# Attention steps of two heads on 32-row tiles, and the experts' three products in one PSUM bank

## The chip, the core and the metric

The kernel runs on one core of a Trainium2 chip, in one launch. The metric is the device time in microseconds (us), the median of several runs. The core's engines run side by side, each through its own list of instructions in order, and wait for each other on semaphores: TensorE (PE: matrix products, with weight loads shown apart as PEld), VectorE (DVE), ScalarE (ACT), GpSimd (POOL), and SyncE (SP), which issues most transfers. Products go to PSUM, which has eight banks of 128 partitions x 512 f32; DVE and ACT take them out.

## The reference, cut to what matters

Sixteen samples of 512 tokens x 128 channels go through two layers. In each, a mixer's output is multiplied by a gate that a mixture of experts computes, and is added to the sample. Layer 0's mixer is a recurrence with decay; layer 1's is attention with 16 heads of 8 channels.

```python
xn = _layernorm(x)
s = _L0_attn_ref(xn, ...)              # recurrence with decay over 512 tokens
x = x + s * _silu(_L0_ffn_ref(xn, ...))    # top 2 of 8 experts, 128 -> 256 -> 128
xn = _layernorm(x)
s = _L1_attn_ref(xn, ...)              # below
x = x + s * _silu(_L1_ffn_ref(xn, ...))    # top 2 of 8 experts, and a shared one
# _L1_attn_ref
scores = norm * jnp.einsum('hbqk,hbnk->hbqn', Q, K)   # 16 heads of 8 channels, 512 x 512
attn = jax.nn.softmax(scores, axis=-1)
heads = jnp.einsum('hbqn,hbnv->hbqv', attn, V)
```

## The kernel before

The work is cut into steps `(sample, layer, kind, ...)`. `due_times` gives each a due time for an even and an odd sample, from constants found by tuning (`PERIOD`, `UNIT_EVERY`, `GATE_AFTER` and so on); a sample comes every `PERIOD` on that scale. All steps of all samples are sorted once per engine by due time plus an offset per engine and kind (`LATER`), and each engine runs its list in that order. So steps of several samples and of both layers lie between each other, and each engine goes through them in a fixed order.

The eight banks are `mix` and `attn` (all small products of layer 0 and of layer 1), `h`, `g` and `y` (the experts), `s` and `st` (scores), and `pv`. Each is one 128x512 bank with two semaphores, `filled` and `emptied`; `fills` says which bank a step fills, and before PE fills a bank, `room` waits until the content before has been taken out.

**Attention.** Four heads make a group; a sample has four groups. `stack` makes for a group `qs`, and from the keys' product `keys` makes `ks`, with four ACT instructions (L1046), one a head, of 32 rows x 512 each: head j has rows 32j to 32j+31 of its own copy and the other rows stay zero, so that a product over all 128 rows is that head's scores. A step `smax` is one head and one tile of 128 queries: one product of 128x512 into bank `s` (L887), and a maximum over it on DVE (L1445). When a group's 16 maxima are there, `mrow` turns them and SP copies them into rows 24 and 25 of each 32 rows of `qs`, so that the next product is the score less the maximum. A step `soft` is one head and one tile of 128 keys: one product into bank `st` (L902), and an exponential on ACT into `probs` (L1063), a ring of ten tiles. `pv` multiplies eight such tiles by the values (16 products of 128x32, L916). A sample has 64 `smax` and 64 `soft`. The due time of a `soft` lies just before that of an `smax` of the next group, so on PE a `soft` and an `smax` mostly stand one behind the other.

**Experts.** Rows of two samples are sorted by expert and worked on in pairs of blocks of 128 rows: twelve pairs and four units of the shared expert per two samples and both layers, 28 units, so 224 in all. A unit is `up` (products into bank `h`, L728; tanh on ACT, L984; a product on DVE, L1329, which empties `h`), `gate` (products into bank `g`, L728; a product on DVE, L1337, which empties `g`), and `down` (products into bank `y`, L747). Two units' `down` share one content of `y`, which `yout` copies out on ACT (L992). Loads of expert weights go through a ring of four slots on SP.

Of the kernel before, what the change touches and what calls it, by code (L numbers as in the profile page):

```python
# [54 lines left out]
PRING = 10  # L55
# [20 lines left out]
PERIOD = 150.23  # L76
MIX_START = 0.87
MIX_EVERY = 5.92
DECAYS_BEFORE = 6.54
CROSS_BEFORE = 8.47  # L80
FINISH_AFTER = -0.17
UNIT_START = -34.02
UNIT_EVERY = 10.7
GATE_AFTER = 3.13
DOWN_AFTER = 9.35
XT_BEFORE = 4.54
WEIGHTS_BEFORE = 16.23
GATHER_AFTER = 6.79
COMBINE_AFTER = 10.63
YOUT_AFTER = -0.21  # L90
NORM0_AT = 23.93
NORMT_AFTER = 4.21
ROUTE_AFTER = 1.57
RANK_AFTER = 4.52
SCATTER_AFTER = 12.02
FETCH_AFTER = 2.44
LAYER1_AFTER = 20.48
NORM1_AFTER = 3.02
ROUTE1_AFTER = 3.47
QK_EVERY = 3.72  # L100
SOFT_AFTER = 16.36
STACK_BEFORE = 7.93
PV_AFTER = 3.83
MROW_AFTER = 3.83
HEADS_AFTER = 2.59
LAST_AFTER = 6.24
SCATTER_EVERY = 2.81
GATHER_EVERY = 1.89
NORM0_GAP = 10.98
MIX0_EARLY = 2.6  # L110
MIX0_STEP = -0.05
UNITS0_EARLY = -1.68
SOFT0_EARLY = -0.5
UNITS15_EARLY = 6.45
SOFT15_EARLY = -37.9
ROUTE15_EARLY = -4.04
NORMX_AFTER = 1.04
WEIGH_AFTER = 1.35
PLACE_AFTER = 2.79
YN_AFTER = 1.7  # L120
KEYS_EVERY = 0.38
FETCH_BEFORE = 25.67
# [99 lines left out]
def attention(d, start):  # L222

    every = PERIOD / (NG * HG * NT)
    for g in range(NG):
        for i in range(HG * NT):
            at = start + every * (HG * NT * g + i)
            soft_at = at + every * HG * NT + SOFT_AFTER
            d[1, "smax", HG * g + i // NT, i % NT] = at
            d[1, "soft", HG * g + i % HG, i // HG] = soft_at  # L230
            if i % (2 * HG) == 2 * HG - 1:
                d[1, "pv", g, i // (2 * HG)] = soft_at + PV_AFTER
        d[1, "stack", AQ, g] = max(start + every * HG * NT * g - STACK_BEFORE, d[1, "qk", AK] + 0.1)
        d[1, "stack", AK, g] = max(start + every * HG * NT * g - STACK_BEFORE / 2, d[1, "qk", AK] + 0.2)
        for j in range(HG):
            d[1, "keys", g, j] = d[1, "stack", AK, g] + abs(KEYS_EVERY) * j
# [12 lines left out]
MIXED = ("mixin", "lora", "decay", "proj", "value", "diag", "pair", "level", "cross128", "cross256", "cross512", "wkvsum", "wkv", "yn", "wkvT",  # L249
         "finish", "decays")  # L250
PLACED_IN = ("route", "weigh", "place", "rank", "scatter", "fetch")
EXPERTS = ("weights", "xT", "up", "gate", "down", "yout", "shared")


def due(step):

    n, layer, kind = step[:3]
    at = DUE[n % DUO][step[1:]]
    if n == 0 and layer == 0:
        if kind in MIXED:  # L260
# [3 lines left out]
    elif n == 0 and kind in ("stack", "keys", "smax", "mrow", "soft", "pv", "headsT"):  # L264
        at -= SOFT0_EARLY
    elif n >= B - DUO and layer == 1:
        if kind in EXPERTS + ("gather", "combine", "mixed"):
            at -= UNITS15_EARLY
        elif kind in PLACED_IN:
            at -= ROUTE15_EARLY  # L270
        elif n == B - 1 and kind in ("stack", "keys", "smax", "mrow", "soft", "pv", "headsT", "outT"):
            at -= SOFT15_EARLY * (at - PERIOD) / PERIOD
        elif kind == "finish":
            at -= UNITS15_EARLY
    return PERIOD * n + at


def fills(step):

    n, layer, kind, *which = step  # L280
    if kind in ("up", "gate"):
        return [HB if kind == "up" else GB]
    if kind == "down":
        p = pair_of(layer, which[0])
        return [YB] if p is None or p % 2 == 0 else []
    if kind in ("smax", "soft"):

        if n == 0 and kind == "smax" and which[0] < HG and which[1] % 2:
            return [TB]
        if n == B - 1 and kind == "soft" and which[0] % 2:  # L290
            return [SB if which[0] >= NH - HG else MISC[0]]
        return [SB if kind == "smax" else TB]
    if kind == "pv":
        return [VB] if which[1] == 0 else []
    if kind in ("keep", "load", "mixed", "norm", "decays", "weights", "yout", "shared", "scatter", "fetch", "gather", "combine", "normx", "weigh", "place", "yn", "keys"):
        return []
    return [MISC[layer]] * (2 if kind in ("mixin", "decay") else 1)
# [31 lines left out]
def quad_fill(n, layer, m):  # L329

    return fill((n, layer, "down", 2 * m + FT * layer), YB)
# [1278 lines left out]
```

## Time and profile before

| | |
|---|---|
| median of three runs | 2727.41 us (2727.06 to 2733.49) |
| span of the profiled execution, the time that the trace covers | 2756.3 us |
| span less median | 28.9 us |
| busy, share of the span | PE 84%, DVE 58%, ACT 49%, POOL 45% |
| mean granted clock of TensorE | 0.946 of full speed |

PE's busy time counts matmuls as they are modelled, from start to end, though the next one starts before the end of the last; so rows of one matmul are longer than the pace at which they follow each other. "Idle before" in a row is the time in which the engine did nothing before such instructions, and what released it. Times in the timeline are counted from the start of the span.

### The profile page before, as it was taken

The page shows a single profiled execution, that of the slowest core. Times are in us where ns is not written, and L with a number is a line of the kernel's source. Part 1 is how long each engine was busy: PE and PEld are TensorE (multiplying, and loading weights), DVE is VectorE, ACT ScalarE, POOL GpSimd, SP SyncE. Part 2 cuts the span into 40 slices and gives each one's busy share as a digit, 9 for nine tenths or more (in the row PEclk, how much of TensorE's full clock was granted, in tenths as well). Part 3 has the DMA queues.
Part 4 walks back from the last instruction along what each step waited for, and adds up shares of the span by engine and source line. Part 5 has one row for each costly group of instructions (what it writes and reads, how often), then busy time and mean ns, then how long its engine had stood idle before and what let it go on. Part 6 is the DMA issues. An engine that isn't in the chain of part 4 may idle for free. (4 is left out here: it accounts for less than half of the span.)

```text
span 2756.3 us, 50388 instructions
## 1 busy us (share of the span) xinstructions
PE 2327.5 (84%) x16602; PEld 1579.5 (57%) x16602; DVE 1609.7 (58%) x3864; ACT 1350.3 (49%) x2485; POOL 1237.6 (45%) x1364
## 2 busy tenths in 40 slices
PE   1666889898998989898898989889898889998785
PEld 1553556566665656566565656556565656665363
DVE  2336465766657475665657465665647566665452
ACT  0222555455554546545554545545554555555453
POOL 3144435364633645444732646435643646323503
PEclk5768899999999999999999999999999999999897
DMA  3320223323333333323332333324333332321132
GB/s 104 111 75 12 68 91 95 106 73 111 98 100 89 99 99 99 94 77 111 101 103 82 99 93 97 107 75 121 100 90 93 96 102 85 110 72 41 53 107 68
DMA packets 308767, 248.27 MB, mean 90 GB/s; under 512 B 31040, under 2 KB 300064, under 8 KB 308512
## 3 DMA queue, kind: packets, MB, share of 16 engines
q1 hardware_dynamic: 292128, 211.46, 25.7%
q0 software_dynamic: 16384, 33.59, 4.1%
q8 instruction: 138, 2.26, 0.3%
q14 instruction: 117, 0.96, 0.1%
HBM read 195.77 MB, written 48.10 MB: 88 GB/s over the span
## 5 line engine op out<-in xcount | busy, mean ns | idle before, releaser
L1445 DVE TENSOR_REDUCE rowmax<-bank_s 128x1 f32<-128x512 f32 x1016 | 698.5, 687 | 565.6 <-PE bank_s L887 542.3
L1063 ACT ACTIVATE probs<-bank_st 128x512 f32<-128x512 f32 x992 | 589.4, 594 | 462.7 <-PE bank_st L902 431.9
L902 PE MATMUL bank_st<-qs,ks 128*128 128x512 f32 x992 | 512.6, 517 | 59.3 <-ACT probs L1063 58.0
L887 PE MATMUL bank_s<-ks,qs 128*128 128x512 f32 x1016 | 448.6, 442 | 93.8 <-DVE rowmax L1445 84.9
L1207 POOL DMA_INDIRECT yg<-ys_d,index x256 | 249.8, 976 | 260.7 <-issue 242.1
L902 PEld LDWEIGHTS bank_st<-qs,ks 128*128 128x128 f32 x992 | 191.5, 193 | 234.5 <-ACT probs L1063 140.6
L887 PEld LDWEIGHTS bank_s<-ks,qs 128*128 128x128 f32 x1016 | 197.0, 194 | 207.4 <-DVE rowmax L1445 173.6
L1329 DVE SCALAR_TENSOR_TENSOR hid<-hid,bank_h 128x512 f32<-128x512 f32 x224 | 148.6, 664 | 223.7 <-ACT hid L984 216.7
L916 PE MATMUL bank_pv<-probs,v 128*32 128x512 f32 x2048 | 253.8, 614 | 0.8 <-ACT probs L1063 0.8
L728 PEld LDWEIGHTS bank_h<-xT_sb,wbuf 128*128 128x128 f32 x1472 | 202.6, 202 | 27.9 <-issue 14.6
L1125 POOL TENSOR_TENSOR pause_sb<-ones_sb,power_sb 128x8 f32<-128x8 f32 x128 | 214.2, 1674 | 3.9
L728 PE MATMUL bank_h<-xT_sb,wbuf 128*128 128x128 f32 x1472 | 211.7, 288 | 4.6 <-DMA wbuf<-down 2.4
L728 PEld LDWEIGHTS bank_g<-xT_sb,wbuf 128*128 128x128 f32 x1472 | 195.0, 195 | 30.7 <-issue 20.0
L747 PEld LDWEIGHTS bank_y<-wbuf,hid 128*128 128x128 f32 x1472 | 193.8, 193 | 23.8 <-DVE hid L1337 7.1
L1146 POOL TENSOR_TENSOR xmixT<-moved,xnT 128x512 f32<-128x512 f32 x80 | 86.9, 1086 | 264.2 <-DVE moved L1367 259.7
L747 PE MATMUL bank_y<-wbuf,hid 128*128 128x128 f32 x1472 | 199.6, 278 | 4.2 <-DVE hid L1337 4.1
L728 PE MATMUL bank_g<-xT_sb,wbuf 128*128 128x128 f32 x1472 | 200.9, 279 | 0.0
L984 ACT ACTIVATE hid<-bank_h 128x512 f32<-128x512 f32 x224 | 130.2, 581 | 130.4 <-PE bank_h L728 121.7
L1046 ACT ACTIVATE ks<-bank_attn,cols_sb 32x512 fp32r<-32x512 f32 x256 | 173.7, 679 | 16.0 <-PE bank_attn L879 13.1
L1133 POOL TENSOR_TENSOR rstd<-vareps,power_sb 128x4 f32<-128x4 f32 x32 | 32.5, 1015 | 316.5 <-DVE vareps L1288 316.5
L1337 DVE TENSOR_TENSOR hid<-hid,bank_g 128x512 f32<-128x512 f32 x224 | 148.0, 661 | 28.7 <-PE bank_g L728 13.6
L1195 POOL DMA_INDIRECT xs_d<-xn,index x128 | 127.3, 995 | 61.7 <-DVE index L1555 31.6
(245 smaller groups left out, 3659.4 us busy)
## 6 DMA issues: line engine op xcount, KB each, us to landing
wbuf<-up SPq DMA_DIRECT2D x368, 128.0 KB
wbuf<-gate SPq DMA_DIRECT2D x368, 128.0 KB
wbuf<-down SPq DMA_DIRECT2D x368, 128.0 KB
xs_sb<-xs_d SPq DMA_DIRECT2D x80, 256.0 KB
ys_d<-y_sb SPq DMA_DIRECT2D x80, 256.0 KB
xn<-x SPq DMA_DIRECT2D x16, 256.0 KB, 3.2
x<-x SPq DMA_DIRECT2D x16, 256.0 KB, 4.1
yg<-ys_d,index POOLq DMA_INDIRECT x256
```

What stands on the lines that cost most here:

```text
L728: last = mm(ps[:, (FT * i + f) * P:(FT * i + f + 1) * P], wbuf[:, load % WRING, part, f * P:(f + 1) * P], rows, start=True, stop=True)
L747: last = mm(bank[YB][:, blk % 4 * P:(blk % 4 + 1) * P], hid[:, NUMBER[n, layer, "up", u] % HRING, (FT * i + f) * P:(FT * i + f + 1) * P], ...
L887: mm(room(s, b)[:], qs[:, slot, q * P:(q + 1) * P], ks[:, slot, j, :], start=True, stop=True).then_inc(filled[b], 1)
L902: mm(room(s, b)[:], ks[:, slot, j, k * P:(k + 1) * P], qs[:, slot, :], start=True, stop=True).then_inc(filled[b], 1)
L916: last = mm(ps[32 * j:32 * j + 32, :], v1_all[:, k, (DK + 1) * (HG * g + j):(DK + 1) * (HG * g + j) + VCOLS], probs[:, slot, :], start=k = ...
L1046: last = A(ks[rows, (NG * n + g) % RING, j, :], content((n, 1, "stack", AK, g), misc)[rows, :], ACT.Identity, bias=cols_sb[rows, COL_KONE: ...
L1063: A(probs[:, tile % PRING, :], ps[:], ACT.Exp).then_inc(emptied[b], 1)
L1125: tt(pause_sb[:], ones_sb[:].to_broadcast([P, 8]), power_sb[:], ALU.pow).then_inc(rested, 1)
L1207: pool.indirect_dma_start(yg[layer][:, k, q, :], None, ys_d[layer][:, :], where).then_inc(gathered[layer], 16)
L1329: v.scalar_tensor_tensor(out=hid[:, i % HRING, 0:wide], in0=hid[:, i % HRING, 0:wide], scalar=1.0, in1=bank[HB][:, 0:wide], op0=ALU.add, o ...
L1337: v.tensor_tensor(hid[:, i % HRING, 0:wide], hid[:, i % HRING, 0:wide], ps[:, 0:wide], ALU.mult).then_inc(emptied[GB], 1)
L1445: v.reduce_max(rowmax[:, h // HG % 2, NT * (h % HG) + q:NT * (h % HG) + q + 1], content(s, b)[:], AX).then_inc(emptied[b], 1)
```

## The change

A step of attention now takes two heads. `ks` is one tile with the four heads in 32 rows each, filled by one ACT instruction per group instead of four; the step `keys` is gone. Each step makes two products over 32 rows, on different rows of the array and into two different banks; banks `s` and `st` are two banks wide. One DVE instruction takes both heads' maxima (a 128x2x512 input), one ACT instruction both heads' exponentials (128x1024). A sample has 32 `smax` and 32 `soft`. They come in the order tile by tile, pair by pair, and `soft` takes the pairs in the opposite order, so that a `soft` of heads 2 and 3 stands beside an `smax` of heads 0 and 1. The ring of probabilities has eight places of two tiles.

The two banks for this come from the experts: `up`, `gate` and `down` all fill one bank, `x`, and `down` is copied out on ACT after each unit (half of `y_sb` each time), so PE waits before each of the three. The semaphores `down_done` give way to `filled["x"]`. Most constants of the order have new values, the whole table `LATER` too; for PE it moves `up` from -0.14 to 0.3, `gate` from -0.06 to -0.04, and leaves `down` at -1.15, and `UNIT_EVERY` stays 10.7.

```diff
-PRING = 10
+PRING = 8
+PAIR = 2
...
-PERIOD = 150.23
+PERIOD = 150.11
-GATE_AFTER = 3.13
-DOWN_AFTER = 9.35
-XT_BEFORE = 4.54
-WEIGHTS_BEFORE = 16.23
+GATE_AFTER = 3.88
+DOWN_AFTER = 9.32
+XT_BEFORE = 3.9
+WEIGHTS_BEFORE = 13.3
-SOFT_AFTER = 16.36
+SOFT_AFTER = 18.56
-MROW_AFTER = 3.83
+MROW_AFTER = 6.3
-KEYS_EVERY = 0.38
...
-    every = PERIOD / (NG * HG * NT)
+    fills_each = NT * HG // PAIR
+    every = PERIOD / (NG * fills_each)
     for g in range(NG):
+        for i in range(fills_each):
+            at = start + every * (fills_each * g + i)
+            soft_at = at + every * fills_each + SOFT_AFTER
+            d[1, "smax", g, i // PAIR, i % PAIR] = at
+            d[1, "soft", g, i // PAIR, 1 - i % PAIR] = soft_at
+            if i % 4 == 3:
+                d[1, "pv", g, i // 4] = soft_at + PV_AFTER
...
-HB, GB, YB, SB, TB, VB = "h", "g", "y", "s", "st", "pv"
-BANKS = MISC + (HB, GB, YB, SB, TB, VB)
+XB, SB, TB, VB = "x", "s", "st", "pv"
+BANKS = MISC + (XB, SB, TB, VB)
+WIDE = (SB, TB)
...
-    if kind in ("up", "gate"):
-        return [HB if kind == "up" else GB]
-    if kind == "down":
-        p = pair_of(layer, which[0])
-        return [YB] if p is None or p % 2 == 0 else []
+    if kind in ("up", "gate", "down"):
+        return [XB]
...
-        ks = sb("ks", [P, RING, HG, T], F32R)
+        ks = sb("ks", [P, RING, T], F32R)
-        probs = sb("probs", [P, PRING, T])
+        probs = sb("probs", [P, PRING, PAIR, T])
...
+        def pair_slot(n, g, k, pair):
+
+            return ((NG * n + g) * NT * HG // PAIR + PAIR * k + 1 - pair) % PRING
...
                 elif kind == "down":
-                    pe.wait_ge(emptied[GB], fill((n, layer, "gate", u), GB))
+                    pe.wait_ge(emptied[XB], fill((n, layer, "gate", u), XB))
-                    if p is None or p % 2 == 0:
-                        room(s, YB)
+                    room(s, XB)
...
                 elif kind == "smax":
-                    mm(room(s, b)[:], qs[:, slot, q * P:(q + 1) * P], ks[:, slot, j, :], start=True, stop=True).then_inc(filled[b], 1)
+                    ps = room(s, b)
+                    for i in range(PAIR):
+                        rows = slice(32 * (PAIR * pair + i), 32 * (PAIR * pair + i) + 32)
+                        last = mm(ps[:, i * T:(i + 1) * T], qs[rows, slot, q * P:(q + 1) * P], ks[rows, slot, :], start=True, stop=True)
+                    last.then_inc(filled[b], 1)
...
                 elif kind == "soft":
-                    mm(room(s, b)[:], ks[:, slot, j, k * P:(k + 1) * P], qs[:, slot, :], start=True, stop=True).then_inc(filled[b], 1)
+                    ps = room(s, b)
+                    for i in range(PAIR):
+                        rows = slice(32 * (PAIR * pair + i), 32 * (PAIR * pair + i) + 32)
+                        last = mm(ps[:, i * T:(i + 1) * T], ks[rows, slot, k * P:(k + 1) * P], qs[rows, slot, :], start=True, stop=True)
+                    last.then_inc(filled[b], 1)
...
-                elif kind == "yout":
-                    A(y_sb[:, i % 2, 0:count, :], tiles(bank[YB])[:, 0:count, :], ACT.Copy).then_inc(emptied[YB], 1)
+                elif kind == "down" and pair_of(layer, which[0]) is not None:
+                    act.wait_ge(filled[XB], fill(s, XB))
+                    A(y_sb[:, i % 2, 2 * (p % 2):2 * (p % 2) + count, :], tiles(bank[XB])[:, 0:count, :], ACT.Copy).then_inc(emptied[XB], 1)
...
-                elif kind == "keys":
-                    last = A(ks[rows, (NG * n + g) % RING, j, :], content((n, 1, "stack", AK, g), misc)[rows, :], ACT.Identity,
-                             bias=cols_sb[rows, COL_KONE:COL_KONE + 1])
+                    else:
+                        A(ks[:, slot, :], content(s, misc)[:], ACT.Identity, bias=cols_sb[:, COL_KONE:COL_KONE + 1]).then_inc(emptied[misc], 1)
...
-                    A(probs[:, tile % PRING, :], ps[:], ACT.Exp).then_inc(emptied[b], 1)
+                    A(probs[:, pair_slot(n, g, k, pair)].rearrange("p i c -> p (i c)"), content(s, b)[:], ACT.Exp).then_inc(emptied[b], 1)
...
-                    v.reduce_max(rowmax[:, h // HG % 2, NT * (h % HG) + q:NT * (h % HG) + q + 1], content(s, b)[:], AX).then_inc(emptied[b], 1)
+                    ps = content(s, b)[:].rearrange("p (i c) -> p i c", i=PAIR)
+                    peaks = rowmax[:, g % 2, 0:NT * HG].rearrange("p (j q) -> p j q", q=NT)
+                    v.reduce_max(peaks[:, PAIR * pair:PAIR * pair + PAIR, q], ps, AX).then_inc(emptied[b], 1)
...
```

## Rows read from the trace of the kernel before

**Rows 1.** First line of the profile page, whole execution.

```profile
span 2756.3 us, 50388 instructions
```

**Rows 2.** Two stretches: length, busy PE PEld DVE ACT POOL (count), PEclk, DMA, GB/s.

```profile
450.00:2400.00 1950.00, 1742.56 (x12873) 1197.51 (x12871) 1232.12 (x2951) 1038.94 (x1922) 947.57 (x1040) 0.99 0.33 97
2400.00:2756.00 356.00, 277.56 (x1716) 174.38 (x1716) 176.01 (x366) 170.88 (x309) 114.01 (x122) 0.91 0.23 68
```

**Rows 3.** Groups of instructions, 450 to 2400 us: busy, mean ns, idle before, releasers.

```profile
L1445 DVE TENSOR_REDUCE rowmax<-bank_s 128x1 f32<-128x512 f32 x793 | 545.1, 687 | 427.5 <-PE bank_s L887 406.6 <-issue 16.2
L1063 ACT ACTIVATE probs<-bank_st 128x512 f32<-128x512 f32 x793 | 471.0, 594 | 361.6 <-PE bank_st L902 333.7 <-issue 23.5
```

**Rows 4.** Who waited for whom, whole execution: us in total, times, longest.

```profile
PEld bank_s L887 <- DVE rowmax L1445: 173.6, 257, 2.3
PEld bank_st L902 <- ACT probs L1063: 140.6, 201, 3.0
PE bank_s L887 <- DVE rowmax L1445: 84.9, 129, 1.8
PE bank_st L902 <- ACT probs L1063: 58.0, 102, 2.6
PE bank_h L728 <- DMA wbuf<-down: 2.4, 3, 1.1
```

**Rows 5.** Timeline of PE and its weight loads: consecutive score and `stack` products.

```profile
1315.89 0.40 PE L902 MATMUL bank_st<-qs,ks 128*128 128x512 f32 x1
1316.13 0.39 PE L887 MATMUL bank_s<-ks,qs 128*128 128x512 f32 x1
...
1315.32 0.19 PEld L878 LDWEIGHTS bank_attn<-qk_hi,select_sb 128*128 128x128 f32 x1 [1.14 <-issue]
1315.43 0.19 PEld L879 LDWEIGHTS bank_attn<-qk_lo,select_sb 128*128 128x128 f32 x1
```

**Rows 6.** Timeline of PE around one `pv`, from windows that cut it.

```profile
1324.40 0.50 PE L728 MATMUL bank_h<-xT_sb,wbuf 128*128 128x128 f32 x3
1324.83 1.92 PE L916 MATMUL bank_pv<-probs,v 128*32 128x512 f32 x16
...
1326.14 0.61 PE L916 MATMUL bank_pv<-probs,v 128*32 128x512 f32 x4
1326.68 0.50 PE L902 MATMUL bank_st<-qs,ks 128*128 128x512 f32 x1
```

**Rows 7.** Timeline of one expert unit and the start of the next.

```profile
1323.84 1.05 PE L728 MATMUL bank_h<-xT_sb,wbuf 128*128 128x128 f32 x8
...
1324.99 0.60 ACT L984 ACTIVATE hid<-bank_h 128x512 f32<-128x512 f32 x1 [0.26 <-PE bank_h L728]
...
1326.71 0.68 DVE L1329 SCALAR_TENSOR_TENSOR hid<-hid,bank_h 128x512 f32<-128x512 f32 x1
...
1327.36 1.06 PE L728 MATMUL bank_g<-xT_sb,wbuf 128*128 128x128 f32 x8
...
1331.99 1.05 PE L747 MATMUL bank_y<-wbuf,hid 128*128 128x128 f32 x8
...
1333.08 0.60 ACT L992 ACTIVATE y_sb<-bank_y 128x512 f32<-128x512 f32 x1 [0.25 <-PE bank_y L747]
...
1333.45 1.05 PE L728 MATMUL bank_h<-xT_sb,wbuf 128*128 128x128 f32 x8
```

**Rows 8.** Groups by shape, whole execution: the same operation at two widths; `keys`.

```profile
L1046 ACT ACTIVATE ks<-bank_attn,cols_sb 32x512 fp32r<-32x512 f32 x256 | 173.7, 679 | 16.0 <-PE bank_attn L879 13.1 <-issue 0.2
L992 ACT ACTIVATE y_sb<-bank_y 128x512 f32<-128x512 f32 x80 | 47.3, 591 | 20.4 <-PE bank_y L747 18.9 <-issue 1.5
L992 ACT ACTIVATE y_sb<-bank_y 128x384 f32<-128x384 f32 x16 | 7.8, 486 | 3.0 <-PE bank_y L747 2.9
...
L1337 DVE TENSOR_TENSOR hid<-hid,bank_g 128x512 f32<-128x512 f32 x208 | 141.4, 680 | 27.2 <-PE bank_g L719 12.3 <-PE bank_g L728 12.2 <-issue 2.0
L1337 DVE TENSOR_TENSOR hid<-hid,bank_g 128x256 f32<-128x256 f32 x16 | 6.6, 412 | 1.4 <-PE bank_g L728 1.3
```

More of the change, by code:

```diff
@@ new lines @@
+GATE_AFTER = 3.88
+DOWN_AFTER = 9.32
+XT_BEFORE = 3.9
+WEIGHTS_BEFORE = 13.3
+GATHER_AFTER = 6.39
+COMBINE_AFTER = 12.46
+YOUT_AFTER = 0.15
+NORM0_AT = 28.34
+NORMT_AFTER = 3.82
+ROUTE_AFTER = 1.23
+RANK_AFTER = 4.09
+SCATTER_AFTER = 11.97
+FETCH_AFTER = 3.21
+LAYER1_AFTER = 20.48
+NORM1_AFTER = 3.24
+ROUTE1_AFTER = 3.14
+QK_EVERY = 3.61
+SOFT_AFTER = 18.56
+STACK_BEFORE = 7.92
+PV_AFTER = 3.62
+MROW_AFTER = 6.3
+HEADS_AFTER = 2.59
+LAST_AFTER = 7.81
+SCATTER_EVERY = 2.61
+GATHER_EVERY = 1.86
+NORM0_GAP = 11.73
@@ L222, in attention @@
 def attention(d, start):
-    every = PERIOD / (NG * HG * NT)
+    fills_each = NT * HG // PAIR
+    every = PERIOD / (NG * fills_each)
     for g in range(NG):
[L226 to L236, printed above, removed]
+        for i in range(fills_each):
[5 more added lines that the diff above has]
+                d[1, "pv", g, i // 4] = soft_at + PV_AFTER
+        d[1, "stack", AQ, g] = max(start + every * fills_each * g - STACK_BEFORE, d[1, "qk", AK] + 0.1)
+        d[1, "stack", AK, g] = max(start + every * fills_each * g - STACK_BEFORE / 2, d[1, "qk", AK] + 0.2)
         d[1, "mrow", g] = at + MROW_AFTER
@@ L263, in due @@
             at -= UNITS0_EARLY
-    elif n == 0 and kind in ("stack", "keys", "smax", "mrow", "soft", "pv", "headsT"):
+    elif n == 0 and kind in ("stack", "smax", "mrow", "soft", "pv", "headsT"):
         at -= SOFT0_EARLY
@@ L270, in due @@
             at -= ROUTE15_EARLY
-        elif n == B - 1 and kind in ("stack", "keys", "smax", "mrow", "soft", "pv", "headsT", "outT"):
+        elif n == B - 1 and kind in ("stack", "smax", "mrow", "soft", "pv", "headsT", "outT"):
             at -= SOFT15_EARLY * (at - PERIOD) / PERIOD
@@ L294, in fills @@
         return [VB] if which[1] == 0 else []
-    if kind in ("keep", "load", "mixed", "norm", "decays", "weights", "yout", "shared", "scatter", "fetch", "gather", "combine", "normx", "weigh", "place", "yn", "keys"):
+    if kind in ("keep", "load", "mixed", "norm", "decays", "weights", "yout", "shared", "scatter", "fetch", "gather", "combine", "normx", "weigh", "place", "yn"):
         return []
@@ L301 @@
 UPS = [s for s in PLAN if s[2] == "up"]
-DOWNS = [[s for s in PLAN if s[1:3] == (i, "down")] for i in (0, 1)]
 LOADS = [s for s in PLAN if s[2] == "weights"]
@@ L329, in quad_fill @@
 def quad_fill(n, layer, m):
-    return fill((n, layer, "down", 2 * m + FT * layer), YB)
+    return fill((n, layer, "down", min(2 * m + 1, PAIRS - 1) + FT * layer), XB)
 def order(engine):
@@ L472, in two_layer_kernel @@
         ys_d = [nc.dram_tensor(f"ys_d{i}", (NB * P, C), F32) for i in range(2)]
-        bank = {b: ctx.enter_context(nc.psum_tensor(f"bank_{b}", [P, T], F32)) for b in BANKS}
+        bank = {b: ctx.enter_context(nc.psum_tensor(f"bank_{b}", [P, PAIR * T if b in WIDE else T], F32)) for b in BANKS}
         s_load = sem("s_load")
@@ L714, in step @@
                 elif kind in ("up", "gate"):
-                    u, part = which[0], 0 if kind == "up" else 1
-                    b = HB if kind == "up" else GB
+                    u, part, b = which[0], 0 if kind == "up" else 1, XB
                     if pair_of(layer, u) is None:
```

153 lines of the change are left out of this document (61 added, 92 removed).

## The prediction

> **What bounds the kernel now.** I read the span first [rows 1], then the engines' busy time by stretch, to see whether one engine fills the steady part [rows 2]. From 450 to 2400 us PE is busy 1742.6 of 1950 us, 89%, at a granted clock of 0.99, that is, almost always at 2.4 GHz; DVE 63%, ACT 53%. The groups give the sample's length [rows 3]: 793 maxima in 1950 us at 64 a sample are 12.4 samples, so 157.4 us a sample, and a `smax` and a `soft` every 1950/793 = 2.46 us.
>
> PE is near its end, but busy here counts each matmul to its modelled end. So I went to the waits [rows 4]. PE stands idle 84.9 us for the maximum and 58.0 us for the exponential, 143 together; its weight loads stand idle 173.6 + 140.6 = 314 us for the same two. The first figure misses the part of a wait that lies under the tail of the matmul before, the second counts waits that a running matmul covers. The true loss lies between; I take the middle, 228 us. That is 8% of the run, and no other wait of PE for an engine comes near it. A score bank holds one tile, so PE can go no faster through the scores than product, 0.69 us of maximum or 0.59 us of exponential, and the handoffs [rows 3], and whatever else stands in the DVE's or ACT's list first lengthens that.
>
> So two things can be won: PE's own time in the scores, and the waits at two banks. Work taken from ACT or DVE is worth nothing by itself.
>
> **The change part by part, in microseconds of the whole run.**
>
> *Products of the scores.* There are 16 x 64 `smax` and as many `soft`, 2048 products, and they follow each other at 1316.13 - 1315.89 = 0.24 us though each row is 0.40 long [rows 5]: 492 us. After, there are 1024 pairs of 32 rows. This trace has no two products on different rows of the array at once; it has four on different columns: 16 `pv` products take four rounds, (1326.14 - 1324.83)/3 = 0.437 us a round for two passes of 512 columns in f32, not one by one [rows 6]. One bound is that a pair costs as two, 492 and no gain. The other is that it costs as one, 246. I expect overlap, but each half needs its own weights, and loads that may run follow at 1315.43 - 1315.32 = 0.11 us [rows 5]: a pair is 0.24 + 0.11 = 0.35, 358 in all. **-134** (-246 to 0).
>
> *Going in and out of the 32-row shape.* Before a `pv`, the last three f32 products start at 1324.40; such products go at (1324.40 - 1323.84)/5 = 0.112 us [rows 6, 7], so they would be through at 1324.74, and `pv` starts at 1324.83: 0.09 more. After `pv`, the next product comes 0.54 us after the last round's start, 0.10 more than a round [rows 6]. A change of shape costs 0.095. `soft` and `smax` stand together in 512 couples, in and out once each: 1024 x 0.095 = **+97**. If no couple stays together it is 195; if the 32-row shape changes without loss, 0.
>
> The Trainium skill (TensorEngine Tiling (Array Packing), Key Properties) says that a change of tiling mode drains the TensorE. Taken as a full drain of a score product, its row's 0.40 less its pace 0.24, this would be 0.16 a change, 164 in place of 97, and the sum below 2664; the rows around `pv` show less, 0.09 and 0.10, so I keep 97.
>
> *Waits at the score banks.* Steps come half as often, every 4.9 us. An exponential of 1024 costs more by 512 x (591 - 486)/128 ns = 0.42, so 1.01; a maximum of 1024 by 512 x (680 - 412)/256 ns = 0.54, so 1.22 [rows 3, 8]. Against this the next step leaves 2.46 us more, and the longest wait in the run is 3.0 us, the mean 0.6 to 0.7 [rows 4]. Nearly each wait falls within the new slack. I keep a fifth, for steps that come in clusters: 0.8 x 228 = **-183** (half of 143, -72, to all of 314).
>
> *The experts' one bank.* PE now waits before `gate` until `up` is emptied, and before the next `up` until `down` is copied out. `down` waited for the same product on DVE before, so that is no new wait. The unit shown [rows 7]: `up` starts at 1323.84, its bank is free when DVE ends, 1326.71 + 0.68 = 1327.39; `gate` started at 1327.36, so it would have waited some 0.1. `down` starts at 1331.99, its copy ends at 1333.68, and the next `up` started at 1333.45: 0.3 more. On PE's list the new constants widen `up` to `gate` from 3.21 to 3.54 and `down` to `up` from 2.36 to 2.83 and narrow `gate` to `down` from 5.13 to 4.33. But ACT's queue now holds exponentials of 1.01. I take 0.2 for each of 2 x 224 handoffs: **+90** (0 to 0.6 each, one exponential's 0.59 ahead in the queue: 270). DVE and ACT behind a late `up` hold back maxima and exponentials, which the slack above now covers.
>
> *ACT and DVE.* `keys` drops from 256 x 0.679 = 174 to some 64 x 0.6 = 38 [rows 8]; exponentials from 1024 x 0.594 to 512 x 1.01, 91 less; 88 more copies of `down` at some 0.4 cost 35 or less. DVE saves 512 x 0.15 = 77. All under PE, which has no idle time on them but that counted: 0. If PE were no longer the bound, they would start to pay.
>
> *The new order.* Loads of weights come later by 16.23 - 13.3 = 2.9 on the planner's scale. PE waits for weights 2.4 us in the whole run [rows 4], and their slots still open with `down`. They stand in SP's list beside fetches, `yout` and `mrow`, and a late one would hold back its unit on PE. `mrow`'s copies get 18.56 - 16.36 = 2.2 more before the first `soft`, and lose 2.5 to the later `mrow`. I take 0; the price of an unlucky order is in the range.
>
> Sum: -134 + 97 - 183 + 90 = -130. The profiled execution would go from 2756.3 to 2626; the median stands 28.9 lower, so 2727.4 - 130 = 2597.
>
> **The rivals.**
>
> *A later bound eats half* (2662). With PE at some 145 us a sample, layer 0's recurrence, whose steps pass PE, ACT, POOL and DVE one after another in one bank, is late next. For it: PE is only 89% busy, so other waits exist. Against it: the two waits of rows 4 are by far the largest.
>
> *The pairs don't overlap* (2731). The first term is 0: +97 - 183 + 90 = +4. For it: no row shows it. Against it: `pv`'s columns overlap [rows 6].
>
> *All four products of a couple overlap* (2362). They use four different row strips and four banks, and go as a `pv` round does, 512 x 0.24 = 123: -369 + 97 - 183 + 90 = -365 if their weights hide. Against it: weights of 128 columns at 0.11 each, three after the first, make it 0.57 a couple, -200 and 2531. By the Trainium skill (TensorE: Matmul & The Clock Gate, Part 3) four row tiles of 512 columns ran 3.07 times as fast; 512 x 0.96/3.07 would be 160 us, and the estimate 2399. No run here shows it yet.
>
> *The shared expert bank is the new bound* (2777), the other side. PE's list is fixed, so each late tanh or copy stops everything behind it. At 0.6 a handoff, +270 - 220 = +50. It decides from 220/448 = 0.49 us a handoff. For it: the unit shown had 0.03 us less than it needed at `gate` and 0.23 less at `up` [rows 7], and these are now real waits in 14 units a sample. Against it: the new gaps are wider by 0.3 and 0.5.
>
> **How the numbers follow.** A difference under 0.3% can't be told from none here. Chances: the forecast 0.50 (own range 2520 to 2665, from pairs at their bounds against shape changes at theirs); half eaten 0.13; no overlap 0.10 (half of it within 0.3%, the rest split); all four overlap 0.10; expert bank 0.14; an order that starves PE in another place, slower, 0.03. Faster: 0.50 + 0.13 + 0.10 + 0.02 = 0.75; same 0.05; slower 0.14 + 0.03 + 0.03 = 0.20. The range 2440 to 2765 leaves out the better part of the four-fold overlap and the worse part of the expert bank, under 0.2 together.
>
> **What would show it.** The pair: start to start of its two products (0.11 or less: overlap; 0.24: none). The shape: the gap between a couple and its neighbours, 0.09 to 0.10. The waits: PE idle before the score products down from 143 us to under 50. The experts: PE idle before L728's `gate` and `up`, new, near 90 us, released by DVE's and ACT's work on bank `x`. The sample: 157.4 us down to some 149. Wrong would be: PE idle at the expert bank above 220 us, pairs 0.24 apart, or PE's idle time moved to layer 0's bank.

## The result, and the profile after

| | before | after |
|---|---|---|
| median of four runs each | 2730.45 us (2727.06 to 2734.69) | 2635.28 us (2630.76 to 2650.09) |
| ratio | | 0.9661, interval 0.9633 to 0.9689 |
| span of the profiled execution | 2756.3 us | 2632.7 us |
| PE busy / idle (span less busy) | 2327.5 / 428.8 us | 2171.8 / 460.9 us |
| mean granted clock | 0.946 | 0.899 |

The change is 3.4% faster, 95 us. The forecast was 130. The first surprise stands in the table: PE's busy time falls by 156 us, yet its idle time does not fall, it rises by 32, and the granted clock is lower.

The page of the changed kernel, span and engines, and the same two kinds of stretch as [rows 2] (length; busy PE, PEld, DVE, ACT, POOL; granted clock; DMA share; GB/s):

```profile
span 2632.7 us, 48854 instructions
...
PE 2171.8 (82%) x16602; PEld 1373.2 (52%) x16602; DVE 1557.7 (59%) x3351; ACT 1165.3 (44%) x1877; POOL 1244.9 (47%) x1364
```

```profile
450.00:2400.00 1950.00, 1699.38 (x13613) 1082.40 (x13615) 1262.30 (x2668) 952.46 (x1542) 994.37 (x1087) 0.95 0.34 101
2400.00:2633.00 233.00, 161.63 (x917) 90.54 (x914) 100.20 (x181) 85.80 (x119) 71.33 (x73) 0.77 0.24 70
```

The groups that answer to [rows 3] and the narrow copy of [rows 8], from 450 to 2400 us:

```profile
L1439 DVE TENSOR_REDUCE rowmax<-bank_s 128x2 f32<-128x1024 f32 x423 | 515.9, 1220 | 270.6 <-PE bank_s L886 268.8
...
L1056 ACT ACTIVATE probs<-bank_st 128x1024 f32<-128x1024 f32 x423 | 432.8, 1023 | 277.7 <-PE bank_st L904 273.3 <-issue 0.3
...
L993 ACT ACTIVATE y_sb<-bank_x 128x256 f32<-128x256 f32 x158 | 59.1, 374 | 78.5 <-PE bank_x L744 77.9
```

423 maxima at 32 a sample are 13.2 samples, 147.5 us each (157.4 before). The two wide instructions take 1.22 and 1.02 us, as worked out (1.22, 1.01).

PE's waits, which answer to [rows 4] (us in total, times, longest):

```profile
PE bank_x L726 <- DVE hid L1321: 68.8, 82, 2.2
PE bank_mix L711 <- DMA xs_sb<-xs_d: 61.7, 8, 34.5
...
PE bank_mix L796 <- ACT xT_sb L978: 39.4, 8, 6.4
...
PE bank_st L904 <- ACT probs L1056: 11.9, 16, 1.9
...
PE bank_s L886 <- DVE rowmax L1439: 5.8, 6, 1.3
PE bank_x L726 <- ACT y_sb L993: 5.6, 13, 0.5
```

The waits at the score banks are nearly gone, 18 us instead of 143. In their place stand a wait at the experts' one bank, and one that was hardly there before: layer 0's L796 waits 39.4 us, eight times, for ACT's copy of `xT` (1.6 us before). Of the 61.7 us for the fetch of sorted rows, 34.5 are one wait at the start, as before the change (34.4). Here is one of the eight places, first PE, then ACT, then POOL in the same stretch:

```profile
1308.58 0.50 PE L904 MATMUL bank_st<-qs,ks 32*128 32x512 f32 x2
1308.58 0.49 PE L886 MATMUL bank_s<-ks,qs 32*128 32x512 f32 x2
1314.51 2.29 PE L796 MATMUL bank_mix<-rT,kT 64*64 64x64 f32 x32 [5.43 <-ACT xT_sb L978]
...
1318.73 3.34 PE L918 MATMUL bank_pv<-probs,v 128*32 128x512 f32 x16
1321.99 1.16 PE L777 MATMUL bank_attn<-sq,xnT 128*128 128x128 f32 x8
1323.08 0.50 PE L904 MATMUL bank_st<-qs,ks 32*128 32x512 f32 x2
1323.09 0.50 PE L886 MATMUL bank_s<-ks,qs 32*128 32x512 f32 x2
1323.52 0.71 PE L726 MATMUL bank_x<-xT_sb,wbuf 128*128 128x128 f32 x4
```

```profile
1306.12 1.02 ACT L1056 ACTIVATE probs<-bank_st 128x1024 f32<-128x1024 f32 x1 [2.69 <-PE bank_st L904]
1313.25 0.63 ACT L1088 ACTIVATE expd<-moved 128x512 f32<-128x512 f32 x1 [6.11 <-POOL moved L1218]
1313.78 0.58 ACT L978 ACTIVATE xT_sb<-bank_mix 128x512 f32<-128x512 f32 x1
```

```profile
1310.99 1.01 POOL L1188 DMA_INDIRECT xs_d<-xgate,index  x1 [0.28 <-POOL xgate L1182]
1312.03 0.62 POOL L1217 TENSOR_TENSOR moved<-cum 128x256 f32<-128x256 f32 x1
1312.60 0.61 POOL L1218 TENSOR_TENSOR moved<-cum 128x256 f32<-128x256 f32 x1
```

Read from the bottom: POOL scatters layer 1's gated rows until 1312.00 and only then makes the differences of layer 0's `decays`; ACT has been standing 6.1 us at the exponential that needs them, with the copy of `xT` behind it in its list; PE stands 5.4 us. The clock then falls (columns as in the windows above):

```profile
1300.00:1311.00 11.00, 8.96 (x74) 5.02 (x71) 6.34 (x8) 4.31 (x6) 9.49 (x12) 1.00 0.40 123
1311.00:1322.00 11.00, 7.44 (x57) 4.27 (x57) 2.52 (x3) 3.63 (x6) 8.03 (x12) 0.53 0.02 6
1322.00:1333.00 11.00, 10.42 (x129) 8.55 (x126) 6.67 (x9) 6.53 (x10) 3.24 (x6) 1.00 0.22 69
```

0.53 is nearly all at 1.2 GHz: the `pv` at 1318.73 takes 3.34 us where one at full clock took 1.92 [rows 6].

The same timeline settles the products. At 1323.08 all four products of a couple start within 0.01 us, and the next product starts 0.44 later. From the starts of all of PE's products in the trace, a couple behind the experts' products begins 0.205 us after the last of them, 0.09 more than their own pace of 0.112. A pair that stands alone is followed 0.43 later, so two products hold PE as long as four do, while one product over 128 rows took 0.24 [rows 5]. So a couple costs 0.44 + 0.09 = 0.53 us with its changes of shape, where four products at 0.24 [rows 5] were 0.96: PE has 0.43 x 512 = 220 us less to do, not the net 37 (-134 + 97) of the prediction. The Trainium skill (TensorE: Matmul & The Clock Gate, Part 3) says that products on different rows start about 4 ns apart; the trace agrees (0.01 us is its resolution). Its factor of 3.07 is not reached here: 0.96/0.53 is 1.8, and 2.2 without the way in.

So two questions are open: where did the rest of 220 us go, and were the other terms right?

### The profile page after: what moved, and what is told of

The parts are those of the page before. It is cut to its first block and busy times, and to the rows that moved or that the text cites. A ratio compares the mean times of both kernels' runs of the same rounds, so it can differ in the third digit from the quotient of the medians.

```text
span 2632.7 us, 48854 instructions
## 1 busy us (share of the span) xinstructions
PE 2171.8 (82%) x16602; PEld 1373.2 (52%) x16602; DVE 1557.7 (59%) x3351; ACT 1165.3 (44%) x1877; POOL 1244.9 (47%) x1364
## 5 line engine op out<-in xcount | busy, mean ns | idle before, releaser
L1439 DVE TENSOR_REDUCE rowmax<-bank_s 128x2 f32<-128x1024 f32 x508 | 619.7, 1220 | 334.0 <-PE bank_s L886 331.5
L1056 ACT ACTIVATE probs<-bank_st 128x1024 f32<-128x1024 f32 x508 | 519.7, 1023 | 349.2 <-PE bank_st L904 343.7
L726 PE MATMUL bank_x<-xT_sb,wbuf 128*128 128x128 f32 x2944 | 446.8, 297 | 80.0 <-DVE hid L1321 68.8
L726 PEld LDWEIGHTS bank_x<-xT_sb,wbuf 128*128 128x128 f32 x2944 | 387.7, 203 | 178.4 <-DVE hid L1321 99.5
L1321 DVE SCALAR_TENSOR_TENSOR hid<-hid,bank_x 128x512 f32<-128x512 f32 x224 | 149.0, 665 | 243.4 <-ACT hid L986 241.6
L904 PE MATMUL bank_st<-qs,ks 32*128 32x512 f32 x1016 | 265.1, 517 | 12.6 <-ACT probs L1056 11.9
L886 PE MATMUL bank_s<-ks,qs 32*128 32x512 f32 x1016 | 266.1, 519 | 6.0 <-DVE rowmax L1439 5.8
L744 PE MATMUL bank_x<-wbuf,hid 128*128 128x128 f32 x1472 | 215.8, 291 | 7.9 <-DVE hid L1329 7.5
L1329 DVE TENSOR_TENSOR hid<-hid,bank_x 128x512 f32<-128x512 f32 x224 | 148.7, 664 | 119.1 <-PE bank_x L726 105.6
L744 PEld LDWEIGHTS bank_x<-wbuf,hid 128*128 128x128 f32 x1472 | 193.2, 202 | 41.1 <-issue 20.0
```

The lines of the kernel that those rows point to most:

```text
L726: last = mm(ps[:, (FT * i + f) * P:(FT * i + f + 1) * P], wbuf[:, load % WRING, part, f * P:(f + 1) * P], rows, start=True, stop=True)
L744: last = mm(bank[XB][:, i * P:(i + 1) * P], hid[:, NUMBER[n, layer, "up", u] % HRING, (FT * i + f) * P:(FT * i + f + 1) * P], wbuf[:, load ...
L886: last = mm(ps[:, i * T:(i + 1) * T], qs[rows, slot, q * P:(q + 1) * P], ks[rows, slot, :], start=True, stop=True)
L904: last = mm(ps[:, i * T:(i + 1) * T], ks[rows, slot, k * P:(k + 1) * P], qs[rows, slot, :], start=True, stop=True)
L1056: A(probs[:, pair_slot(n, g, k, pair)].rearrange("p i c -> p (i c)"), content(s, b)[:], ACT.Exp).then_inc(emptied[b], 1)
L1321: v.scalar_tensor_tensor(out=hid[:, i % HRING, 0:wide], in0=hid[:, i % HRING, 0:wide], scalar=1.0, in1=bank[XB][:, 0:wide], op0=ALU.add, o ...
```

## The experiments

**e3. One term alone: the experts' bank.** The kernel before, with this part of the change only.

```diff
-HB, GB, YB, SB, TB, VB = "h", "g", "y", "s", "st", "pv"
+XB, SB, TB, VB = "x", "s", "st", "pv"
...
-    if kind in ("up", "gate"):
-        return [HB if kind == "up" else GB]
+    if kind in ("up", "gate", "down"):
+        return [XB]
```

> The kernel before with the experts' half of the change alone: up, gate and down all fill one bank, down is copied out after each unit; attention, the order and all constants stay those of before. My recorded step: +90 us (448 handoffs at 0.2). From the trace of after, PE's waits before up, gate and down grew by about 6.7 us a sample, so theory A says +90 to +110 us, to 2820 to 2840 us. Rival (in this order DVE and ACT come later to the bank, since score work of half the width lies between): up to +270 us. Rival (PE's waits at the score banks take the same time anyway, the waits overlap): under +40 us.

2828.45 us (2820.9 to 2831.19), ratio 1.0364 (1.034 to 1.0388): +100 us. The term of +90 stands in size. The waits at bank `x` are part of it: over all of PE's rows they sum to 66 us, where the three banks before had 9; and PE is busy 38 us longer than in e6 below. Its largest waits at `x`, and those at the score banks, which are still near those of [rows 4]:

```profile
PE bank_s L880 <- DVE rowmax L1437: 69.1, 107, 1.6
PE bank_st L895 <- ACT probs L1055: 58.8, 116, 2.6
PE bank_x L722 <- DVE hid L1321: 39.5, 39, 7.4
...
PE bank_x L722 <- ACT y_sb L984: 8.7, 19, 1.0
```

**e2. No row tiles.** Both products of a step over all 128 rows.

```diff
-    last = mm(..., qs[rows, slot, q * P:(q + 1) * P], ks[rows, slot, :], ...)
+    last = mm(..., qs[:, slot, q * P:(q + 1) * P], ks[:, slot, :], ...)
...
-    last = mm(..., ks[rows, slot, k * P:(k + 1) * P], qs[rows, slot, :], ...)
+    last = mm(..., ks[:, slot, k * P:(k + 1) * P], qs[:, slot, :], ...)
...
-        kone[32 * j + 24:32 * j + 26] = 1.0
+        kone[32 * j + 24:32 * j + 26] = 0.25
```

> The changed kernel with the two products of each step over all 128 rows again, so that no product lies on a part of the rows and no shape changes. What this computes differs: each score is the sum over the group's four heads, and the maximum enters at a quarter from each of the four. Number, width and order of all instructions are the changed kernel's, those of DVE and ACT with their two-head width too. Theory A (four-fold overlap, PE's stream sets the steady state): a couple costs 4 x 0.24 = 0.96 us against about 0.52 with its two changes of shape, 512 couples, +225 us, to about 2860 us. My recorded step (pairs at 0.35, less 0.095 a change of shape): +37 us, about 2672. Rival B (other engines set the pace): between 0 and +100 us.

2661.14 us (2653.35 to 2671.73): only 26 above the changed kernel. The number that my step gave, +37, is close, but for a wrong reason: in the timeline the four products start one after another (the second of each two at 1397.85 and 1398.31), and PE has some 0.42 x 512 = 215 us more to do.

```profile
1397.54 0.70 PE L904 MATMUL bank_st<-qs,ks 128*128 128x512 f32 x2
1398.08 0.63 PE L886 MATMUL bank_s<-ks,qs 128*128 128x512 f32 x2
```

```profile
PE 2304.6 (87%) x16602; PEld 1603.6 (60%) x16602; DVE 1560.3 (59%) x3351; ACT 1173.0 (44%) x1877; POOL 1246.9 (47%) x1364
```

Busy time and idle time of PE make the span, so the account is exact. Busy: 2304.6 - 2171.8 = 133 more. Idle: (2660.3 - 2304.6) - 460.9 = 105 less. And the clock is 0.933, not 0.899. Laid over PE's busy time, the trace's clock records show PE busy at half clock for 248 us here and for 366 with row tiles. Half of that is what the clock takes, 124 and 183; the rest of the busy time I call the work at full clock, 2180 and 1989. So of 192 us of work that the row tiles save by this count (215 by the pace), 59 are lost to the clock, 105 to waits for other engines, and 28 are left, the difference of the two profiled spans.

**e1. The couple's four rows.** `smax` takes the pairs in the same order as `soft`, so that a couple uses the same 64 rows.

```diff
-            d[1, "smax", g, i // PAIR, i % PAIR] = at
+            d[1, "smax", g, i // PAIR, 1 - i % PAIR] = at
...
-                    if (q, pair) == (0, 0):
+                    if (q, pair) == (0, 1):
...
-                    last = (n, 1, "smax", g, NT - 1, PAIR - 1)
+                    last = (n, 1, "smax", g, NT - 1, 0)
```

> The changed kernel with one edit: smax takes the two pairs of heads in the same order as soft, so that a couple (one soft, one smax beside it) uses the same 64 rows of the array instead of the two halves. Each instruction of DVE and ACT is what it was, and so is each product. Theory A (the four products of a couple start together because they lie on four different sets of rows, and PE's stream sets the steady state): the second pair has to follow the first by about 0.24 us, 512 couples, +100 to +125 us, to about 2740 us, all of the gain of the change given back. Rival B (the four-fold overlap is there, but layer 0's recurrence and POOL set the pace by now): the 0.24 us vanish in PE's waits, under +30 us. Rival C (the overlap doesn't hang on the rows): no change within 8 us, and the four products still start together.

2702.0 us (2698.02 to 2706.02): +67, between A and B. The overlap does hang on the rows; now the second pair starts 0.33 later:

```profile
1410.55 0.50 PE L904 MATMUL bank_st<-qs,ks 32*128 32x512 f32 x2
1410.88 0.40 PE L886 MATMUL bank_s<-ks,qs 32*128 32x512 f32 x2
```

Busy rises by 131, idle falls by 64. What is odd is that this kernel is slower than the one over all rows by 41 us, although its couple is shorter. By the same count its work at full clock is 109 us less than there, but the clock takes 107 more, and PE stands idle 41 us longer. Its granted clock is 0.887 against 0.933. Here it falls at 1234.5, behind 3.50 us in which PE was idle for only 0.74, and stays low in a stretch that PE fills:

```profile
1224.00:1231.00 7.00, 5.12 (x24) 2.27 (x24) 0.18 (x1) 0.60 (x1) 0.00 (x0) 0.52 0.69 212
1231.00:1234.50 3.50, 2.76 (x20) 1.77 (x17) 1.07 (x1) 1.74 (x4) 0.00 (x0) 0.99 0.08 27
1234.50:1241.00 6.50, 6.50 (x25) 4.79 (x23) 2.62 (x5) 2.65 (x4) 4.00 (x4) 0.50 0.20 60
1241.00:1248.00 7.00, 7.00 (x25) 4.89 (x24) 1.91 (x2) 2.10 (x4) 5.99 (x6) 0.50 0.11 30
```

**e8. More work for a better clock.** A product over all rows ahead of each `soft`, overwritten by it.

```diff
                     ps = room(s, b)
+                    mm(ps[:, 0:T], ks[:, slot, k * P:(k + 1) * P], qs[:, slot, :], start=True, stop=True)
```

> The changed kernel with one more product in each soft step, over all 128 rows into the first of the step's two banks, which the step's own products then overwrite: 512 products of 128x512 more for PE, nothing more for any other engine. Theory A (with products over 32 rows the granted clock falls more often and stays low longer; PE's stream sets half of the steady state): the mean granted clock rises from 0.90 to 0.92 or more although PE has more to do, and the time rises by 40 to 80 us, less than the 123 us of 512 products at 0.24. Rival B (the clock hangs on PE's idle time alone, the rows don't matter): the clock rises a little as PE's idle time is filled, and the time by 0 to 40 us. Rival C (PE's stream sets the whole steady state and the clock doesn't matter): +123 us and the clock as it was.

2682.01 us (2679.72 to 2704.77): +47, within A's bounds; the clock rises to 0.914, short of the 0.92 that A named. Busy +127, idle -80. PE had room: of 127 us more busy time 80 fell into time in which it waited anyway. Since the idle time falls too, this run does not tell A's reason for the better clock (the rows) from B's (the idle time).

**e5. The order.** The changed kernel with the constants of before.

```diff
-PERIOD = 150.11
+PERIOD = 150.23
...
-GATE_AFTER = 3.88
+GATE_AFTER = 3.13
...
-SOFT_AFTER = 18.56
+SOFT_AFTER = 16.36
-MROW_AFTER = 6.3
+MROW_AFTER = 3.83
...
-LATER = {...}    # the table of the changed kernel
+LATER = {...}    # the table of the kernel before
```

> The changed kernel with the constants of the order (period, offsets, the table by engine and kind) of the kernel before; structure, steps and banks are those of the change. My recorded step for the new order: 0, so 2625 to 2645 us. Rival A (the old offsets don't fit steps of two heads, mrow and soft above all: PE waits at the score banks or for rows 24 and 25 again): +30 to +150 us, to 2665 to 2785, with the idle time before the score products back above 100 us. Rival B (the old order leaves POOL and ACT more time around layer 0's differences): -10 to -40 us.

2998.4 us (2989.76 to 3016.49): +363. The step that put the new order at 0 is wrong. Rival A has the sign, but neither the size nor the place: PE waits only 12.3 us for the maximum at bank `s`. What is lost first of all are the couples. In the changed kernel's trace 462 of 541 groups of consecutive score products are a couple, `soft` ahead of `smax`; here 407 `soft` and 403 `smax` stand alone, as these:

```profile
1205.90 0.50 PE L887 MATMUL bank_s<-ks,qs 32*128 32x512 f32 x2
1206.33 1.16 PE L745 MATMUL bank_x<-wbuf,hid 128*128 128x128 f32 x8
1207.41 0.50 PE L905 MATMUL bank_st<-qs,ks 32*128 32x512 f32 x2
1207.85 0.65 PE L851 MATMUL bank_mix<-ident_sb,xmixT 128*128 128x128 f32 x4
```

A pair alone costs its 0.43 and the way in, 0.52, as much as a whole couple: 405 couples torn apart cost 405 x (2 x 0.52 - 0.53) = 207 us more of PE's time. By the count of e2 the work at full clock is 170 us more than in the changed kernel, the clock takes 193 more (376 against 183), and the idle time is 8 less.

**e12. The old order without row tiles.** The edits of e2 and e5 together.

> The changed kernel with the constants of the order of the kernel before (as e5) and both score products over all 128 rows (as e2; each score is the sum over the group's four heads, the maximum at a quarter from each). With this run the change can be taken in steps from one bank for the experts (2828) to two-head steps over all rows in the old order (this run), to the new order (e2, 2661) and to 32 rows (2635); and e5 less this run is what 32 rows cost in the old order, where soft and smax stood next to each other only 28 times in 343. Theory A (the 363 us of the old order come from couples that are torn apart: two more changes of shape each, and the clock): this run at 2660 to 2760, far under e5's 2998; so 32-row products cost 240 us or more in the old order and gain 26 in the new one. Rival B (the old order delays the experts or mrow whatever the rows are): 2900 or more, and the wider steps alone gained nothing in the old order. Between the two: both, in that proportion.

2798.08 us (2792.66 to 2801.88), between the two bounds. So 32 rows cost 200 us in the old order (2998 - 2798) and gain 26 in the new one. Why do they cost anything here? It is not PE's work: a pair alone, 0.52, is only 0.04 longer than two products over 128 rows, 0.48, so 810 of them cost 32 us, and the 93 couples that are left save up to 40. It is not waiting: PE idle is 453.3 us in one and 452.2 in the other. It is the clock, granted at 0.848 with 32 rows and at 0.930 with 128: of PE's busy time 753 us are at half clock in one and 273 in the other, which takes 240 us, while the work at full clock is 53 us less. The other 137 (2798 - 2661) are a loss by the old order that has nothing to do with the rows. The pages of the two old-order kernels, first with 32 rows, then with 128:

```profile
PE 2534.6 (85%) x16602; PEld 1561.3 (52%) x16602; DVE 1550.6 (52%) x3351; ACT 1173.4 (39%) x1877; POOL 1242.9 (42%) x1364
```

```profile
PE 2347.9 (84%) x16602; PEld 1592.0 (57%) x16602; DVE 1551.0 (55%) x3351; ACT 1163.1 (42%) x1877; POOL 1240.9 (44%) x1364
```

This run also stands one step from the experts' bank alone: the old order and one bank, with two-head steps. The waits at the score banks fell from 128 to 16 us, the time by 30. The rest is to be seen at bank `x`, where the sum over PE's rows went from 66 to 136, and less so at the banks of small products, `attn` (38 to 62) and `mix` (177 to 193). In the new order, in e2, bank `x` is back at 62; that is 74 of the 96 us by which PE's idle time is shorter there than here.

```profile
PE bank_x L727 <- DVE hid L1322: 87.3, 88, 2.0
...
PE bank_x L718 <- DVE hid L1322: 28.6, 19, 2.2
...
PE bank_s L887 <- DVE rowmax L1440: 12.7, 19, 2.1
...
PE bank_st L905 <- ACT probs L1057: 3.1, 7, 1.2
```

**e4 and e7. The wait behind POOL.** First (e4), `decays` 6 us earlier on POOL.

```diff
-LATER = {... 'pool': {... 'decays': -0.55, ...
+LATER = {... 'pool': {... 'decays': -6.55, ...
```

> The changed kernel with one number: on POOL alone the step decays of layer 0 is put 6 us earlier in the order, ahead of the last of the sixteen gated rows that POOL scatters for layer 1. Theory A (the stretch in which ACT waits 6.1 us for POOL's differences and PE 5.4 us behind ACT, eight times, with half the clock behind each, is time on the path): -45 to -85 us, to 2550 to 2590 us, and PE's wait for ACT's copy of xT (39.4 us in all) falls under 15. Rival B (POOL itself is late by then: what is moved back comes late in the same stretch, the fetches behind the scatters above all): within 10 us of the changed kernel, and PE's idle time moves to the fetch of the sorted rows.

2664.21 us (2656.09 to 2669.68): +29, a miss. PE's wait for `xT` is still 39.5 us: the first differences stand behind all sixteen scatters as before, since the last scatter is due 8.8 ahead of them, and other samples' `decays` now hold POOL up (its waits for `expd` at one `mixa` line 68.8 us, 45.3 before the edit). The theory was not tested by it. The next one (e7) moves what it means to move:

```diff
-    return sorted(PLAN, key=lambda s: due(s) + LATER[engine].get(s[2], 0.0))
+    early = lambda s: 13.5 if engine == "pool" and s[2:] == ("decays", 0) and s[0] % DUO == 0 else 0.0
+    return sorted(PLAN, key=lambda s: due(s) + LATER[engine].get(s[2], 0.0) - early(s))
```

> The changed kernel with one step moved on POOL alone: in even samples the first differences of layer 0's decays stand ahead of the last two of layer 1's gated scatters instead of behind them (the edit before this one had left them behind all sixteen, because the last scatter's due time lies nine microseconds ahead). Theory A (that wait of ACT and PE is on the path): PE's wait for ACT's copy of xT, 39.4 us in 8 times, falls under 15, and the time by 30 to 60 us, to 2575 to 2605. Rival B (POOL and the fetch of sorted rows behind the scatters, or the next step of the recurrence, come late instead): within 10 us of 2635, with the wait moved to another line. Rival C: slower, as in the edit before (+29), because what the step passes delays the experts' rows.

2596.69 us (2576.63 to 2603.84), ratio to before 0.9504 (0.9471 to 0.9536): 38 us faster than the changed kernel, and the best of all. The wait is gone, and the wait at bank `x` stays (68.2 us). The clock is 0.913 in the profiled execution, the fastest of the four, but 0.899 to 0.913 over all of them, where the changed kernel had 0.893 to 0.904:

```profile
PE bank_mix L797 <- ACT xT_sb L979: 3.3, 7, 1.3
```

Where did this wait come from? The same row in e2, and in e12, which differs from e2 in the order alone:

```profile
PE bank_mix L796 <- ACT xT_sb L978: 25.5, 8, 3.8
```

```profile
PE bank_mix L797 <- ACT xT_sb L979: 1.9, 2, 1.0
```

So it came with the new order and grew with the row tiles. The old order has the first differences behind all sixteen scatters too; whether the new constants or the shorter sample make POOL late was not separated.

**e11. Is the overlap worth more now?** The kernel of e7 over all rows.

> The kernel of e7 with both score products over all 128 rows, as in e2 (each score is again the sum over the group's four heads, the maximum at a quarter from each). In the changed kernel the four-fold overlap was worth 26 us (2661 less 2635). Theory A (part of the overlap's gain was lost in the waits behind POOL's late differences and in the half clock after them): with that wait gone the overlap is worth more, 45 to 90 us, so this comes at 2640 to 2690. Rival B (the gain is lost in waits of every kind, each a little): worth the same 15 to 35, 2612 to 2632. Rival C (this kernel gains as much from the edit as the changed one plus the clock): worth less than 15.

2605.99 us (2604.92 to 2613.72): 9 us above, where e7's own runs spread over 27. Theory A falls, and the number is C's. Busy 2270.8 against 2146.9, 124 more; idle 332.3 against 427.9, 96 less; clock 0.946 against 0.913, all of the profiled executions, of which e7's is its fastest. By the count of e2 the row tiles save 190 us of work in them; 67 go to the clock and 96 to waits. So the lost gain of the overlap was not in that one wait.

**e9b and e10. Two more waits, on the kernel of e7.** `gate` later, and layer 0's scatters earlier.

```diff
-GATE_AFTER = 3.88
+GATE_AFTER = 5.2
```

> The kernel of e7 (changed kernel, first differences ahead of the last two scatters) with one number more: gate of every expert unit is due 5.2 instead of 3.88 after its up, so that DVE and ACT have 1.3 us more to empty bank x before PE comes to gate; down stays. Theory A (the wait before gate, 68.2 us in 79 times in e7, is on the path): it falls under 35 and the time by 15 to 45 us, to 2550 to 2580. Rival B (down takes over the wait, since the second emptying has 1.3 us less): within 10 us of 2597, the wait before down from some 7 to above 30. Rival C (PE waits elsewhere instead): the wait falls and the time stays.

2647.87 us (2633.55 to 2651.95): +51. B's mechanism, and worse than B's number. The wait before `gate` falls from 68.2 to 18.3 us, but the one before `down` rises to 35.2, and the score banks are waited for again, 19.1 us at `s` alone. (On the changed kernel without e7's edit a `gate` due at 4.9 gave no time at all: the engines' fixed lists then wait for each other in a circle at bank `x`.)

```profile
PE bank_x L745 <- DVE hid L1330: 35.2, 51, 3.5
PE bank_s L887 <- DVE rowmax L1440: 19.1, 27, 2.0
```

```diff
-    early = lambda s: 13.5 if ... else 0.0
+    early = lambda s: 13.5 if ... else 4.0 if engine == "pool" and s[1:3] == (0, "scatter") else 0.0
```

> The kernel of e7 with layer 0's scatters 4 us earlier on POOL, which puts each ahead of one or two steps of the odd sample's decays, so that the last scatter and the fetch behind it come some 3 to 5 us sooner. Theory A (the fetch of sorted rows that PE waits for, some 3.8 us every two samples, is the next late thing on the path): that wait falls under 1 us each and the time by 15 to 40 us. Rival B (POOL has no slack there: what passes the decays makes layer 0's level products late): 0 to +40 us, the wait moves to PE's products on layer 0's bank.

2628.08 us (2618.91 to 2650.82): +31, within B's bounds, but not at B's place. Without the first wait of 34, the wait for the fetch goes from 27.0 to 19.7 us, 2.8 each, short of A's 1; a new one of 15.3 us appears at bank `x`, for ACT's `shared_y`, and none at layer 0's bank. What makes the run slower stays open.

**e6. The kernel before, once more.**

> The kernel before, unchanged, profiled once more. The execution whose rows the prediction rests on took 28.9 us more than the median. If those rows were those of a common execution, the idle time before the score products comes again at 143 us (110 to 170) and the span at 2725 to 2735; if the 29 us sat in these waits, it comes at some 115.

Span 2735.7 us, 83.9 + 56.0 = 139.9 us idle before the score products. The rows of the prediction were common ones in that; the 20 us between the two spans lie in other waits.

## Why the prediction was right, and where it was not

The time lies in the range, 38 us above the forecast, and faster was the likeliest sign. That it lies so near is luck: the sum came out near by errors that cancel, 153 us too much for the waits and 137 too little for the order. The runs give a ladder, each rung one part of the change:

| rung | median, us | step | predicted |
|---|---|---|---|
| before (seven runs beside the first rungs) | 2728.80 | | |
| one bank for the experts | 2828.45 | +100 | +90 |
| two-head steps, over all rows, old order | 2798.08 | -30 | -183 |
| new order | 2661.14 | -137 | 0 |
| 32 rows | 2635.28 | -26 | -37 |

The rungs hold in this order only: in the old order 32 rows cost 200. By the runs' intervals the two small ones, -30 and -26, are known to some 13 us.

*Products and shapes* (-134, +97). The mechanism failed. Not two but four products start together, and the argument against the rival, weights at 0.11 each, one after another, is refuted by the timeline: the four weight loads don't hold the products apart. A pair alone costs 0.43, not 0.35. The change of shape was sized right on the way in (0.09). PE's own saving is 220 us by the pace of a couple, where the rival with hidden weights had 369 - 97 = 272; what the rival missed is that little of it becomes time: 26 us in this order, with the rest lost to the clock and to waits (e2).

*Waits at the score banks* (-183). The waits fell as said, 143 to 18. The step that failed is to count them as time won: in the old order they moved to bank `x`, `attn` and `mix`, and PE's idle time stayed (455 us with one bank, 452 with two-head steps).

*Experts' bank* (+90). Right in size: +100, and in the changed kernel 89 us of PE's idle time stand at bank `x`. But the sum had 45 for each of the two handoffs. 72.5 of the 89 are PE waiting for `up` to be emptied, and the copy of `down` costs 5.6.

*New order* (0). Wrong by the most. It is worth 137 us over all rows, 74 of it waits at bank `x`, and 363 with row tiles, since it makes the couples, and torn couples cost both work and clock. I had counted 512 couples without asking what keeps them together.

*Rivals.* None held as written. "A later bound eats half" comes nearest in time (2662). Its chain is there: L796 waits behind ACT behind POOL, and one step on POOL gave 38 us back. But its reason, a faster PE, is not shown, since the wait came with the new order; and with that wait gone the overlap was worth no more than before (9 us, e11). Of the three signs of being wrong one came true in part: PE's waits at layer 0's bank `mix` rose from 197 us (179 in e6) to 238.

*Figures.* Three in the prediction don't come out of its own terms, and none enters the sum. The own range of the forecast, 2520 to 2665: pairs at their bounds against changes of shape at theirs give 2583 to 2634. Some 145 us a sample: 157.4 less 130/16 is 149, as it says further on. And 88 more copies of `down`: the traces have 192 against 96.

Open: which of the new constants carry the 137 us was not separated. Nor is it shown what the clock responds to, the rows themselves, the changes of shape or where the idle time lies; shown is that the same order with the same idle time in total gets 0.930 with products over 128 rows and 0.848 over 32.

## What to carry to other kernels

Where each engine runs a fixed list, a wait that is taken away is won only if what follows on that list is ready: count idle time in total before and after, not the wait. Four products on different rows cost what two do (0.44 and 0.43 us here), but only if they stand side by side, so the order is part of the price; two alone are no cheaper than two over all rows (0.52 with the way in, against 0.48). When PE gets faster, look at the granted clock and at the engine that is now late; here one step on POOL was worth 38 us and the whole overlap 26.

## What the runs showed of the hardware

- Four f32 products of 32 rows x 512 on four different row groups, into four banks, start within 0.01 us and hold PE 0.44; two of them alone hold it 0.43, one over 128 rows 0.24. Two pairs on the same 64 rows start 0.33 apart (e1).
- The granted clock is lower with products over 32 rows: 0.848 against 0.930 at 453 and 452 us of PE idle time, 0.887 with 397 us idle (e1) where 128 rows had 0.933 with 356 (e2). In one stretch of 13.5 us that PE filled it stayed at 1.2 GHz (e1). The Trainium skill (TensorE: Matmul & The Clock Gate, Part 1) says that the clock falls when PE has been idle; the fall shown in the changed kernel agrees, behind 5.4 us of idle time, but the one in e1 came behind 3.50 us of which PE was idle 0.74, so idle time alone does not account for it.
